# Row maxima through DRAM in one transfer each way, and another order of SyncE's steps

**Trace summary.** How to read it: one execution, slowest core, us unless ns; L and a number is a source line. 1 busy time by engine, 2 the same in 40 slices (tenths; PEclk the granted TensorE clock), 3 DMA queues, 4 the chain that set the end, 5 groups by cost and what they waited for, 6 DMA issues and landing times. The chain is left out here.

```text
span 1314.7 us, 25202 instructions
## 1 busy us (share of the span) xinstructions
PE 1004.5 (76%) x9122; PEld 611.5 (47%) x9153; DVE 831.7 (63%) x1910; ACT 481.8 (37%) x839; POOL 386.2 (29%) x475
## 2 busy tenths in 40 slices
PE   3677878787884999999999993788887887844230
PEld 2334444343442444444444441667776876734120
DVE  4566766676643666666676652788888888566222
ACT  0033444353571332332333322456556555311110
POOL 4345554646441000000000004432322330016436
PEclk9997988798995999999999996599999899865575
DMA  4885546464614332132223211332232231040232
GB/s 120 215 153 110 111 102 115 101 116 92 130 27 158 127 115 94 57 127 94 94 73 106 98 56 34 113 99 68 83 99 66 84 99 51 1 129 33 75 110 77
DMA packets 86453, 125.30 MB, mean 95 GB/s; under 512 B 10634, under 2 KB 54592, under 8 KB 82640
## 3 DMA queue, kind: packets, MB, share of 16 engines
q1 hardware_dynamic: 84304, 120.59, 34.9%
q0 software_dynamic: 2048, 3.37, 0.9%
HBM read 92.10 MB, written 32.25 MB: 95 GB/s over the span
## 5 line engine op out<-in xcount | busy, mean ns | idle before, releaser
L920 ACT ACTIVATE e_sg<-ps 128x512 f32<-128x512 f32 x136 | 81.2, 597 | 244.9 <-PE ps L945 232.8
L471 ACT ACTIVATE a_pr<-ps 128x512 f32<-128x512 f32 x192 | 113.3, 596 | 140.5 <-PE ps L539 139.7
L1109 DVE TENSOR_TENSOR e_up<-e_sg,ps 128x512 f32<-128x512 f32 x128 | 87.9, 687 | 106.8 <-PE ps L952 100.9
L732 DVE TENSOR_REDUCE a_nmax<-ps 128x2 f32<-128x512 f32 (+1 forms) x192 | 128.5, 686 | 39.3 <-PE ps L550 37.9
L945 PE MATMUL ps<-e_hT,e_wg 128*128 128x512 f32 x272 | 140.8, 599 | 0.8 <-DVE e_wT L1096 0.8
L961 PE MATMUL ps<-e_hm,e_wd 128*128 128x512 f32 x272 | 139.2, 593 | 1.7 <-DVE e_pause L1107 1.0
L952 PE MATMUL ps<-e_hT,e_wu 128*128 128x512 f32 x272 | 139.8, 596 | 0.0
L506 PE MATMUL ps<-a_mask,identb 128*128 128x256 bf16 (+1 forms) x161 | 55.2, 343 | 56.3 <-DVE a_nmax L732 51.7
L1112 DVE TENSOR_TENSOR e_hm<-e_up,e_wb 128x512 f32<-128x512 f32 x128 | 88.5, 692 | 5.6
L1640 POOL TENSOR_TENSOR a_prod<-a_q,a_kp 128x768 f32<-128x768 f32 (+1 forms) x32 | 53.5, 1692 | 130.1 <-PE ps L1848 126.9
L896 POOL TENSOR_TENSOR e_rstd<-e_mv,eps 128x4 f32<-128x4 f32 x8 | 1.6, 201 | 290.6 <-DVE e_mv L1023 290.6
(11 more groups left out here) (264 smaller groups left out, 2043.8 us busy)
## 6 DMA issues: line engine op xcount, KB each, us to landing
e_wb<-e_wT_d SPq DMA_DIRECT2D x128, 256.0 KB, 3.2
a_gw<-a_gd_d SPq DMA_DIRECT2D x16, 1024.0 KB, 4.9
a_qs<-a_terms_d SPq DMA_DIRECT2D x32, 384.0 KB, 5.1
a_ks<-a_terms_d SPq DMA_DIRECT2D x32, 384.0 KB, 6.4
a_gd_d<-a_gc SPq DMA_DIRECT2D x64, 132.0 KB, 2.4
a_terms_d<-a_parts SPq DMA_DIRECT2D x32, 192.0 KB, 2.2
a_terms_d<-a_parts SPq DMA_DIRECT2D x32, 128.0 KB, 2.1
a_terms_d<-a_parts SPq DMA_DIRECT2D x32, 64.0 KB, 1.8
```

The source lines that it names most:

```text
L471: nc.scalar.activation(dst, src, ACT.Exp).then_inc(exp_done, 1)
L732: nc.vector.tensor_reduce(dst, src, AX_X, ALU.max, negate=True).then_inc(m_read, 1)
L920: nc.scalar.activation(sg[:, par], ps[:, 2 + par], ACT.Silu).then_inc(silu_done, 1)
L1109: nc.vector.tensor_tensor(up[:, par], sg[:, par], ps[:, 4 + par], ALU.mult).then_inc(up_done, 1)
```

**Old kernel.**

- median of 3 runs: 1321.23 us (1316.59 to 1322.26)
- the profiled execution: 1316.59 us, span 1314.7 us
- first attention: from about 20 to 400 us of the span
- TensorE, VectorE busy in 200:225: 20.04 us, 17.07 us
- granted TensorE clock in 200:225: 0.86
- a 64 KB store of `spread_parts`: 1.8 us from issue to landing
- a 384 KB load into `qs`, into `ks`: 5.1 us, 6.4 us

**Task.**

```python
q = apply_rope(q) * scale
k = apply_rope(k)
dots = jnp.einsum('bnih,bnjh->bnij', q, k)
dots = jnp.where(i[:, None] < i[None, :], jnp.float32(-100000.0), dots)
attn = jax.nn.softmax(dots, axis=-1)
o = jnp.einsum('bnij,bnjh->bnih', attn, v)
```

**Patch.** The row maxima go to a DRAM tensor in one transfer and come back in another, with a wait between them, instead of three transfers within SBUF; and SyncE's step `spread_again` is listed ahead of `spread_max`. The counts that others wait for follow.

```diff
+        nparts_d = nc.dram_tensor("a0_nparts_d", [3 * H, L], BF16).ap()
...
-        nsplit, nspread = sem("nsplit"), sem("nspread")
+        nsplit, nstored, nspread = sem("nsplit"), sem("nstored"), sem("nspread")
...
                 sp.wait_ge(nT_read, b.x + 1)
-                for t in range(3):
-                    sp.dma_start(qs[TOP + t:TOP + t + 1, b.k % 3], nparts[H * t:H * t + H]).then_inc(nspread, 16)
-
-            run(sp, [("M", spread_max), ("S", spread_again), ("A", spread_parts)])
+                sp.dma_start(nparts_d, nparts[:]).then_inc(nstored, 16)
+                sp.wait_ge(nstored, b.x * 16 + 16)
+                sp.dma_start(qs[TOP:TOP + 3, b.k % 3], nparts_d.rearrange("(t h) n -> t h n", h=H)).then_inc(nspread, 16)
+
+            run(sp, [("S", spread_again), ("M", spread_max), ("A", spread_parts)])
...
-                hold(act, nspread, 48, b, 0)
+                hold(act, nspread, 16, b, 0)
...
-                        pe.wait_ge(nspread, b.x * 48 + 48)
+                        pe.wait_ge(nspread, b.x * 16 + 16)
```

**Forecast.** In the first attention, about 22 us a batch, TensorE starts the next scores only once the row maxima land in `qs`. Terms 6 + 2 + 6 + 1 = 15 us, less a microsecond of overlap, gave 1335 us, between 1323 and 1349.

**After the run.** Slower: a run takes 1.3% more time than it did.

The changed kernel takes 1342.38 us (median of 4 runs, 1340.29 to 1346.63) against 1321.74 us for the kernel before, measured beside it (1316.59 to 1327.28). The ratio is 1.0132 with a 95% interval of 1.0088 to 1.0177: slower by 12 to 23 us. The profiled execution took 1336.42 us, with a span of 1334.4 us and a granted TensorE clock of 0.856 in place of 0.884. Busy time hardly moved on VectorE (830.6 us in place of 831.7) and ScalarE (481.7 in place of 481.8); on TensorE it is 1018.8 in place of 1004.5 us, at the lower clock. Nine more executions of the changed kernel are on record, this profiled one among them: they took 1332.41 to 1343.23 us, and the median of all 13 is 1340.29.

What follows compares the result with a forecast made beforehand.

Steps and rivals of the forecast that it cites:

- The start-up: First scores: two more 384 KB loads delay the maxima's store to 83.5, then a second transfer; start near 86, +6 us.
- The steady batches: Maxima come 2 to 3 us after TensorE is ready; its 3.32 us VectorE wait absorbs nearly all: about +2 us together.
- The end of the pipeline: No VectorE wait left: scores wait for a second transfer near 364.5 against 358.49, +6 us; last two batches +1.
- The sum: First attention, all terms: 6 + 2 + 6 + 1 = 15 us, less a microsecond of overlap: 1335 us.
- The rival: Small store not held up by earlier loads; start-up keeps its wait, time stays 1321 us; within 0.5% given 0.22.
- The reason given for the delay: Start-up before the change: the three 8 KB transfers took 5.5 us, standing behind the bulk load on the same queue.

**Why the prediction was right in kind and short in one term.**

The forecast was 1335 us, between 1323 and 1349, and slower by over 0.5% with a chance of 0.74. Measured were 1342.38 us, 20.6 us over the kernel before where 14 were forecast (1335 less 1321). By all 13 executions on record, with a median of 1340.29, it is 18.3 over 1322.03.

**Main cause.** SyncE now issues two more bulk loads of 384 KB ahead of the small transfer of the row maxima, and the small one lands only when they have nearly moved. With this order alone, and the maxima on their old route, the kernel took 1333.47 us against 1322.03: +11.4. With the route through DRAM alone it took 1324.11: +2.1. Both together gave +20.6. As ratios the parts multiply to 1.0117, inside the interval of the whole, 1.0088 to 1.0177, so the runs neither show nor exclude a surplus of a few us of the two together.

**The start-up: right.** The first scores were expected near 86 us of the span in place of 79.8, since the store would land with the second pair of bulk loads, at 83.5, and a second transfer of 2 us would follow. The second transfer went out at 83.50 and the scores began at 85.89. The order alone put them at 84.49 and the route alone at 82.00.

**The steady batches: right.** The claim was that the maxima come 2 to 3 us late in each and that a wait for VectorE right behind absorbs this. TensorE's wait for the maxima was 3.02 us in one such batch, its next wait for VectorE 1.14 in place of 3.32, and ten batches added 0.7 us; the forecast had 2. With the new order in the nine loop bodies only, the profiled execution had lost at most 0.66 us by their end against the route alone. It works because TensorE does only two score steps before it waits for VectorE, and VectorE is busy with the layer norm there, itself waiting 1.04 us for GpSimd in either kernel; that chain does not depend on the two steps.

**The end of the pipeline: right in kind, 3 us too small.** The forecast named one late batch with +6 and +1 for the two after, 7 in all. The trace has +7.5 for the late batch, +0.7 behind it, and +2.1 for the batch ahead of it, which the forecast put at nothing: 10.3.

In the late batch the lateness itself is near the forecast: from the copy of the maxima to the first scores 10.2 us went by in place of 4.8, +5.4. What the forecast left out is TensorE's clock. After the idle stretch of 5.36 us TensorE runs slower, and from its first scores to the next copy this batch took 11.34 us in place of 9.25, +2.1. The next two rows are the windows 375:380 of the kernel before and of the changed one (length, TensorE busy and its matmuls, weight loads, VectorE, ScalarE, GpSimd, then the granted clock, the DMA share and GB/s).

```profile
375.00:380.00 5.00, 4.28 (x60) 2.34 (x53) 3.68 (x12) 2.85 (x6) 2.63 (x6) 1.00 0.24 36
```

```profile
375.00:380.00 5.00, 5.00 (x43) 2.68 (x42) 2.44 (x6) 2.23 (x4) 1.36 (x3) 0.60 0.16 23
```

The clock is 0.60 of full in place of 1.00, part of the stretch at 1.2 GHz and part at 2.4, and 43 matmuls fill the 5 us where 60 took 4.28. The order alone shows the same: idle 5.00 us, and +6.9 us in that batch.

The batch ahead of it also starts late (TensorE idle for 3.73 us before 350.98) and has no layer norm left to wait for. It has another wait, 2.88 us for GpSimd, which took up all but 1.3 us of this; the rest of the +2.1 came while the clock was low. But this +2.1 can't be put down to late maxima alone: the same step took 22.76 us, 2.6 more than before, in the run with the route alone, where no maxima were late and TensorE idled for the same 2.9 us. There the clock stayed low for longer. The windows 349:355 of the kernel before and 353:359 of that run, at the same place in the batch (length, TensorE busy and its matmuls, granted clock, DMA share, GB/s):

```profile
349.00:355.00 6.00, 5.35 (x74) 1.00 0.94 180
```

```profile
353.00:359.00 6.00, 5.53 (x43) 0.50 0.95 191
```

**The sum.** The attention was forecast at +15 and shows 6.1 + 0.9 + 2.1 + 7.5 + 0.7 = 17.3 by the last copy of the maxima, and 16.8 by its last projection. The two spans differ by 19.7 us. The remaining 2.9 us appear in the second layer's attention, where the granted clock was 0.91 in place of 0.97 in 1000:1100. No run shows that the change causes this. Executions of the kernel before lie between 1315.48 and 1327.78 us, so this is within what they differ by themselves, and it stays open.

**The rival.** The forecast's own rival, that the small store is not held up by loads issued before it, would have left 1321 us. The store's landings of 9.8 us in the start-up and 7.0 us late in the pipeline refute it; in the last two batches, without bulk loads ahead, the same store took 2.7 and 1.4 us.

**The reason given for the delay was half right.** It was said that the small transfers stand behind the bulk loads on the same queue. With the maxima issued by ScalarE, on a queue of its own (q10 in the trace, where SyncE's is q1), they still took 6.3 us in the median and up to 8.2. So sharing a queue is not needed for the delay; bulk loads under way on another queue do it too. The Trainium skill, "DMA: Bandwidth & Descriptors", section "Issuing engines are not separate DMA queues", says that DMAs of any issuing engine end up on the same 16 DMA engines and that using more issuers saves issue time only; these landings agree. The same page, section "Queues, rings and completion order", says that an engine takes turns between queues packet by packet, from which one would expect a transfer of 8 KB to pass the bulk loads, and also that the write of the semaphore lands only after all earlier writes of that DMA engine, across its queues. The trace does not show such turns, and it shows that the data itself is late: of the three transfers issued from 353.88 on, no packet ran before 359.8, while 145 packets of bulk loads did, and all 96 ran from there to 361.2. In the 13 batches with bulk loads under way the first packet of the small transfers started 4.1 to 6.0 us after the issue, in the other three after 1.2 to 1.3. The semaphore can add little: the last landing was near 362.4, some 1.2 us behind the last packet. What holds the packets back stays open.

**What to carry to other kernels.**

A small transfer that an engine soon waits for has to be issued ahead of bulk transfers that nobody needs yet: here the landing of 24 KB behind 768 KB of later need took 7 us in place of 2, and 9.8 in place of 5.5 in the start-up, where one bulk load stood ahead in either case. A queue of another engine did not help against that. What such a lateness costs is read batch by batch: where another wait follows at once it is free, and the price is paid at the start-up and in the last batches, where that other wait is missing.

**What the runs showed of the hardware.**

A wait of TensorE can cost more than itself, since its clock is low for a while afterwards, and for how long differs between executions. In the start-up of the run with the route alone, TensorE idled 5.11 us in place of 3.50, and its clock stayed low through the next batch. The windows 88:92 of the kernel before and of that run:

```profile
88.00:92.00 4.00, 3.72 (x37) 1.00 0.80 115
```

```profile
88.00:92.00 4.00, 3.64 (x34) 0.50 0.96 183
```

The mask matmul of 256 columns took 0.28 us at 89.36 before, and 0.39 at 91.56 in that run. The record of the clock is not exact in this stretch: the row of before for 80:84 says 1.00, but its mask matmuls took 0.37 and 0.40 us there, as at 1.2 GHz. The first scores were 2.2 us late, and the third score step of the next batch 3.8 us (105.95 in place of 102.11). The length of the wait does not decide this: with the order alone the idle stretch was 7.85 us and in the changed kernel 9.50, and there the lateness of 4.7 and 6.1 us at the first scores was 4.2 and 6.4 two copies of the maxima later. In one late batch the same 2.9 us of idle were followed by some 3 us at the low clock in the kernel before and by some 10 with the route alone, which made the batch 2.6 us longer. What decides it is not shown. The Trainium skill, "TensorE: Matmul & The Clock Gate", part 1, tells of these two clock levels and of the fall to the lower one when the engine idles; the rows agree.
